# A state-space layer with routed experts: one more state weighted on ScalarE, convolution and skip term seeded, two sets of expert weights

**Profile.** How to read it: one execution, slowest core, us unless ns; L and a number is a source line. 1 busy time by engine, 2 the same in 40 slices (tenths; PEclk the granted TensorE clock), 3 DMA queues, 4 the chain that set the end, 5 groups by cost and what they waited for, 6 DMA issues and landing times. The chain is left out here.

```text
span 2636.2 us, 44811 instructions
## 1 busy us (share of the span) xinstructions
PE 2292.0 (87%) x14442; PEld 1989.8 (75%) x14442; DVE 2350.0 (89%) x3113; ACT 1486.6 (56%) x3049; POOL 2035.6 (77%) x1607
## 2 busy tenths in 40 slices
PE   3968689999999999999999899999998999998665
PEld 2965478888887888878888878888887878886554
DVE  7679899999898999899999989989898998989886
ACT  3850555656656565656655565565556556565442
POOL 3340588888888888888888888888888888888763
PEclk7868789999999999999999999999999999999776
DMA  6315035555555556555555555555555555552541
GB/s 212 105 57 179 29 98 162 165 167 156 156 163 157 156 161 174 158 159 160 149 169 155 163 169 161 156 160 153 160 159 171 159 158 161 150 152 59 94 89 35
DMA packets 271178, 379.24 MB, mean 144 GB/s; under 512 B 21492, under 2 KB 166516, under 8 KB 270948
## 3 DMA queue, kind: packets, MB, share of 16 engines
q1 hardware_dynamic: 240292, 332.26, 40.1%
q0 software_dynamic: 28480, 43.94, 9.7%
q10 hardware_dynamic: 2176, 0.18, 0.1%
HBM read 332.59 MB, written 52.10 MB: 146 GB/s over the span
## 5 line engine op out<-in xcount | busy, mean ns | idle before, releaser
L1138 DVE TENSOR_TENSOR_SCAN h<-DA,carry,h 128x512 f32<-128x512 f32 x600 | 764.7, 1276 | 47.1 <-POOL h L550 24.3
L1364 PE MATMUL HT<-ident,h 128*128 128x128 f32 x2912 | 474.8, 292 | 182.0 <-DVE W L1155 93.9
L1364 PEld LDWEIGHTS HT<-ident,h 128*128 128x128 f32 x2912 | 358.6, 150 | 286.2 <-issue 259.2
L550 POOL TENSOR_TENSOR h<-W,bbc 128x512 f32<-128x512 f32 x300 | 408.9, 1400 | 91.9 <-PE HT L1364 42.9
L550 POOL TENSOR_TENSOR h<-du,bbc 128x512 f32<-128x512 f32 x300 | 408.0, 1414 | 88.2 <-PE HT L1364 50.1
L1138 DVE TENSOR_TENSOR_SCAN W<-DA,carry,W 128x512 f32<-128x512 f32 x296 | 377.3, 1276 | 26.0 <-POOL W L550 13.2
L1155 DVE SCALAR_TENSOR_TENSOR W<-HT,cT,W 128x512 f32<-128x512 f32 x480 | 349.5, 728 | 1.4 <-PE HT L1364 1.3
L1155 DVE SCALAR_TENSOR_TENSOR yT<-HT,cT,yT 128x512 f32<-128x512 f32 x480 | 349.3, 728 | 0.0
L817 ACT ACTIVATE DA<-delta,alog 128x512 f32<-128x512 f32 x448 | 302.2, 685 | 29.5 <-DVE h L1138 18.4
L817 ACT ACTIVATE DA<-W,alog 128x512 f32<-128x512 f32 x448 | 302.1, 685 | 28.6 <-DVE h L1138 19.0
L1423 PE MATMUL G<-W,fill 128*128 128x256 f32 x1080 | 274.3, 400 | 0.0
(11 more groups left out here) (227 smaller groups left out, 4307.2 us busy)
## 6 DMA issues: line engine op xcount, KB each, us to landing
W<-in_w_T_dram SPq DMA_DIRECT2D x405, 512.0 KB
bbc<-b_dram SPq DMA_DIRECT2D x256, 256.0 KB
xraw<-in_x_dram SPq DMA_DIRECT2D x64, 256.0 KB, 2.9
xn_dram<-W SPq DMA_DIRECT2D x8, 1032.0 KB, 14.5
W<-in_x_dram SPq DMA_DIRECT2D x32, 256.0 KB, 6.5
moe_dram<-fill SPq DMA_DIRECT2D x32, 256.0 KB, 3.9
out_dram<-tmpA SPq DMA_DIRECT2D x32, 256.0 KB, 2.1
out_dram<-moe_dram POOLq DMA_DIRECT2D x32, 256.0 KB, 4.4
```

The source lines that it names most:

```text
L550: pool.tensor_tensor(h(g), du_pair[n // 2 % 2][:, k, :], bbc[:, g // 4 % BRING, :], ALU.mult).then_inc(s_dbu, 1)
L1138: i = dve.tensor_tensor_scan(h(g), DA[:, g % 2, :], h(g), carry[:, b, s, k:k + 1], ALU.mult, ALU.add)
L1364: i = pe.transpose(HT[:, g % 2, c * P:(c + 1) * P], src, ident[:, :])
```

**Old kernel.**

- median of 3 runs: 2634.42 us
- the profiled execution: 2637.98 us
- its span: 2636.2 us
- TensorE matmuls: 2292.0 us busy (87%)
- VectorE: 2350.0 us busy (89%)
- ScalarE: 1486.6 us busy (56%)
- GpSimd: 2035.6 us busy (77%)
- DMA: mean 144 GB/s

**Computes.**

```python
xn = layernorm(x)
# branch 1: selective state space, 512 channels, 16 states, 4 taps
xr = xn * rsqrt(mean(xn * xn) + eps) * norm_w
x_s, z = split(xr @ in_proj_w.T)
u = silu(causal_depthwise_conv(x_s, conv_w) + conv_b)
dt, B, C = split(u @ x_proj_w.T)
delta = softplus(dt @ dt_proj_w.T + dt_proj_b)
h_t = exp(delta_t * A) * h_(t-1) + (delta_t * u_t) * B_t      # per channel and state
y_t = sum over states of C_t[s] * h_t[s]
mamba = ((y + u * D_param) * silu(z)) @ out_proj_w.T + xn
# branch 2: 8 experts of width 512, two per token
logits = xn @ gate_w.T          # sparse top-2 with a jitter mask gives two weights per token
moe = sum over the two experts e of weight_e * ((silu(xn @ w1[e].T) * (xn @ w3[e].T)) @ w2[e].T)
out = x + mamba + moe
```

**Modification.** ScalarE also makes the C-weighted term of state 11 (`APART`) of the long blocks, into buffers of its own, and TensorE adds it when it transposes `y` back. The last tap of the convolution with the bias, and the skip term `u * D`, are written into PSUM by ScalarE ahead of the matmuls that accumulate there, and the matmuls with diagonal weights for them are gone. Expert weights have two sets of buffers instead of three; the room holds a fourth group of state buffers, and GpSimd's products are made up to eight units ahead instead of four. One of two token tiles per unit is normalised by VectorE. The routing's maxima come from two reductions over all tokens. Several steps of the unit tables are moved by a unit or two. For the first block, work moves from GpSimd to VectorE and back; for the last, the residual is placed early, the experts' rows are loaded and added by VectorE, and the output matmuls go by half.

```diff
-    AHEAD = 4
-    GROUPS = 3
+    AHEAD = 8
+    GROUPS = 4
...
-    WSLOTS = 3
+    WSLOTS = 2
+    APART = 11
     BRING = 3
-    LEAD = 2
+    LEAD = 3
...
+        h_later = late[:, spot:spot + 4 * 2 * T].rearrange("p (r t) -> p r t", r=4)
+        spot += 4 * 2 * T
+        apart = late[:, spot:spot + 2 * NT * DI].rearrange("p (k d) -> p k d", k=2 * NT)
+        spot += 2 * NT * DI
         yT_late = late[:, spot:spot + 2 * NT * DI].rearrange("p (k d) -> p k d", k=2 * NT)
...
+        def scalar_made(g):
+
+            return state_of(g)[0] == 0 or (is_long(g // U) and state_of(g)[0] == APART)
...
+        product_at = []
+        for g in range(UNITS):
+            first = U * first_of_block(g)
+            at = max(g - (AHEAD if is_long(g // U) else 4), first - 4 + (g - first) // 2 if is_long(g // U) else 0)
+            product_at.append(max(at, product_at[-1] if g else -1) if g > 3 else -1)
...
-        XT_UNITS = (4, 13, 18, 23, 30)
+        XT_UNITS = (3, 13, 19, 23, 30)
...
-        INDEX, GATHER = -5, -4
-        XT, XT_COPY, H1, H3, TANH, A2, MULT, Y, YO, SCATTER = 0, 1, 2, 3, 3, 4, 4, 5, 6, 8
+        INDEX, GATHER = -7, -5
+        XT, XT_COPY, H1, H3, TANH, A2, MULT, Y, YO, SCATTER = 0, 1, 2, 3, 3, 4, 5, 5, 6, 8
...
+                if g == END + 42:
+                    sp.wait_ge(s_sc, 16 * NTILES)
+                    sp.dma_start(xr_late[:, :, :], moe_dram[(NB - 1) * T:NB * T, :].rearrange("(t p) d -> p t d", p=P)).then_inc(s_moe, 16)
...
-            exp_ready(0)
-            w_minus_1(0)
-            correction(0)
-            make_delta(0)
-            make_du(0)
-            for g in range(AHEAD):
+            pool.wait_ge(s_id, 10)
+            pool.wait_ge(s_par, NPAR)
+            for c in range(CH):
+                i = pool.tensor_tensor(cwd[:, c, :, :], ident[:, :].unsqueeze(1).to_broadcast([P, TAPS - 1, P]),
+                                       cw[:, c, 0:TAPS - 1].unsqueeze(2).to_broadcast([P, TAPS - 1, P]), ALU.mult)
+            i.then_inc(s_made, 1)
+            for at, to, by in ((0, R, 0.5), (R, R + NS, 0.25), (R + NS, ROWS, 0.5)):
+                pool.tensor_scalar(xpT[:, :, at:to], xpT[:, :, at:to], by, 0.0, ALU.mult, ALU.add).then_inc(s_made, 1)
+            pool.wait_ge(s_outT, 16)
+            pool.tensor_scalar(outT[:, :, :], outT[:, :, :], 0.5, 0.0, ALU.mult, ALU.add).then_inc(s_made, 1)
+            for g in range(4):
...
-                for q in range(NT * i, NT * i + NT):
+                for q in range(NT * i, NT * i + (NT if i < NPRE else 1)):
...
-                act.copy(src[:, :, :], cb[:, 2 * q:2 * q + 2].unsqueeze(2).to_broadcast([P, 2, T])).then_inc(s_seed, 1)
+                for m in range(2):
+                    c = 2 * q + m
+                    i = act.activation(src[:, m, :], xs[:, c, HALO:HALO + T], ACT.Identity, bias=cb[:, c:c + 1],
+                                       scale=cw[:, c, TAPS - 1:TAPS])
+                i.then_inc(s_seed, 1)
+
+            def seed_y(n, q):
+
+                act.wait_ge(s_z, 2 * n + q + 1)
+                act.wait_ge(s_u, 2 * n + 2)
+                if n == 0 and q == 0:
+                    act.wait_ge(s_prep, NPREP)
+                for m in range(2):
+                    c = 2 * q + m
+                    i = act.activation((FA if q else FB)[:, m, :], u2(n)[:, c, :], ACT.Identity, scale=hdpar[:, c:c + 1])
+                i.then_inc(s_sy, 1)
...
+                if s == APART:
+                    if first_of_block(g) > LONG:
+                        act.wait_ge(s_ymm, 2 * (n - 1))
+                    act.activation(apart[:, k, :], HT[:, g % 2, :], ACT.Identity,
+                                   scale=cT[:, n % 4, k % NT, s:s + 1]).then_inc(s_y0, 1)
+                    return
...
-            residual(NB - 1)
-            result(NB - 1)
...
-                for t in range(TILES):
-                    i = dve.max(top8[:, t, :], lg[:, t, :])
-                link(i)
-                vb = top8[:, :, 0:2].rearrange("p t w -> p w t").unsqueeze(3).to_broadcast(full)
...
+                for w in range(2):
+                    link(dve.tensor_reduce(tops[:, w, :], left, AX.X, ALU.max))
+                    top = tops[:, w, :].unsqueeze(2).to_broadcast(one)
+                    link(dve.tensor_tensor(equal_v[:, w, :].rearrange("p (t e) -> p t e", e=E), left, top, ALU.is_equal))
+                    link(dve.tensor_tensor_scan(count, starts, equal_v[:, w, :], 0.0, ALU.mult, ALU.add))
+                    link(dve.scalar_tensor_tensor(out=onehot_v[:, w, :], in0=count, scalar=1.0, in1=equal_v[:, w, :],
+                                                  op0=ALU.is_equal, op1=ALU.mult))
+                    if w == 0:
+                        link(dve.scalar_tensor_tensor(out=rest, in0=onehot_v[:, 0, :], scalar=-3.0e38,
+                                                      in1=lg[:, :, :].rearrange("p t e -> p (t e)"), op0=ALU.mult, op1=ALU.add))
+                        left = rest.rearrange("p (t e) -> p t e", e=E)
...
+            def normalise_odd(i):
+
+                q = NT * i + 1
+                row = xall[:, q, 0:DM].rearrange("p (a k) -> p k a", k=2)
+                dve.tensor_scalar(row, row, at_col(rstd, q), at_col(nm, q), ALU.mult, ALU.add).then_inc(s_nrmv, 1)
...
+            n = NB - 1
+            dve.wait_ge(s_omm, NT * (n + 1))
+            dve.wait_ge(s_moe, 16)
+            dve.wait_ge(s_mamba, 16 * n)
+            dve.tensor_tensor(res, sums(n), xr_late[:, :, :], ALU.add).then_inc(s_res, 1)
...
-                for k in range(TAPS):
-                    i = pe.matmul(dst, cwd[:, c, k, :], xs[:, c, k:k + T], start=False, stop=(k == TAPS - 1),
+                for k in range(TAPS - 1):
+                    i = pe.matmul(dst, cwd[:, c, k, :], xs[:, c, k:k + T], start=False, stop=(k == TAPS - 2),
                                   skip_group_check=True)
...
-                for m in range(2):
-                    c = 2 * q + m
-                    pe.matmul(dst[:, m, :], dskip[:, c, :], u2(n)[:, c, :], start=(m == 0), stop=False,
-                              skip_group_check=True)
                 for m in range(2):
                     c = 2 * q + m
                     for k in range(NT):
                         i = pe.matmul(dst[:, m, k * P:(k + 1) * P], yT(n, k)[:, c * P:(c + 1) * P], ident[:, :],
                                       start=False, stop=True, skip_group_check=True)
+                        if is_long(n):
+                            i = pe.matmul(dst[:, m, k * P:(k + 1) * P], apart[:, n % 2 * NT + k, c * P:(c + 1) * P],
+                                          ident[:, :], start=False, stop=True, skip_group_check=True)
...
-            for t in range(NT):
-                out_mm(NB - 1, t)
+            n = NB - 1
+            pe.wait_ge(s_oacc, NT * (n + 1))
+            for q in range(2):
+                pe.wait_ge(s_y, 2 * n + q + 1)
+                for t in range(NT):
+                    for c in (2 * q, 2 * q + 1):
+                        i = pe.matmul(sums(n)[:, t, :], zs[:, c, t * P:(t + 1) * P], outT[:, c, :], start=False,
+                                      stop=(c == CH - 1), skip_group_check=True)
+                    if q:
+                        i.then_inc(s_omm, 1)
```

More of the change, by code:

```diff
@@ L131, in build @@
         res = tmpA[:, 2:4, :]
-        xrT_own = sb("xrT", [P, 3, KD, T])
+        xr_late = sb("xr", [P, NT, DM])
+        xrT_own = sb("xrT", [P, 4, KD, T])
         xs = sb("xs", [P, CH, HALO + T])
@@ L310, in tiles_at @@
         def tiles_at(g, stage):
[L312 to L315, removed]
+            return TILE_AT.get(g - stage)
         def fills(i, ring):
             return i // ring + 1
[L320 to L325, removed]
+        FRONT = {"normalise": 5, "transpose": 6, "copy_xT": 7, "xs0": 8, "copy_xs0": 11, "xs1": 10, "copy_xs1": 13,
+                 "conv0": 11, "conv1": 12, "conv2": 13, "conv3": 13, "tanh_u0": 14, "silu_u0": 15, "tanh_u1": 15,
+                 "silu_u1": 16, "x_proj": 17, "copy_xdbc": 18, "store_b": 19, "dt": 19, "abs": 21, "exp": 22, "ln": 23,
+                 "sp0": 24, "sp1": 24, "wm": 23, "corr": 23, "delta": 25, "du": 27, "cT": 24, "copy_cT": 27}
+        BACK = {"z0": -2, "tanh_z0": 0, "silu_z0": 1, "z1": 1, "tanh_z1": 3, "silu_z1": 3, "seed_y0": 2, "y0": 3,
+                "gate_y0": 5, "seed_y1": 4, "y1": 5, "gate_y1": 7, "reload": 5, "oacc": 27, "out0": 27, "out1": 29,
+                "result": 32}
         AT = {(name, n): U * max(n - 2, 0) + at for name, at in FRONT.items() for n in range(1, NB)}
@@ L339, in build @@
[L339 to L343, removed]
+        END = U * (NB - LONG)
@@ L344, in build @@
+        place_at(NB - 1, z0=END + 44, tanh_z0=END + 45, silu_z0=END + 46, z1=END + 47, tanh_z1=END + 48, silu_z1=END + 49, seed_y0=END + 48, seed_y1=END + 51, reload=END + 41, oacc=END + 46)
         LOAD_X = {2: 7, 3: 32, 4: 40}
         LOAD_X.update({n: AT["oacc", n - 5] + 1 for n in range(5, NB)})
```

(55 more changed lines are left out.)

90 lines of the change are left out of this document (39 added, 51 removed).

**Forecast.** VectorE and TensorE together were taken to bound the long blocks. Savings of 63 us there, 12 before them and 8 at the end, less 8 given back, made 75 us off 2634: 2559 us, range 2515 to 2605.

**Effect.** Faster: a run takes 6.2% less time than it did.

The changed kernel takes 2474.91 us (median of 4 runs, 2470.73 to 2480.66) against 2635.89 us: a ratio of 0.9384, 95% interval [0.9352, 0.9416], 161 us less. The forecast was 2559 us with a range of 2515 to 2605.

The account below looks back on a forecast made before the run.

Parts of the forecast that it names:

- VectorE and TensorE bound the long blocks together: Long blocks, four fifths of the time: of 160 us VectorE is busy 147.73 and TensorE 145.16.
- A state moved off VectorE saves 41 us: Long blocks: one state of sixteen leaves VectorE, four adds of 729 ns per pair, 2.9 us, 41 us over 14 pairs.
- TensorE "gains a little too and doesn't hold the saving back": TensorE, per pair: sixteen matmuls near 380 ns go and sixteen smaller transposing ones come; a little gain.
- Look-ahead and the later multiply take some idle time: Long blocks: products eight units ahead and a later gating multiply cut VectorE's idle time; 4.5 us per pair including the state.
- The way to the other side: ScalarE's late eviction, longer seeds or two expert-weight sets hold TensorE over 5.5 us per pair; near 2645 us; slower 0.04.
- Opening 12 us, end 8 us, 8 given back: Outside the long blocks: 12 us saved before them, 8 us at the end, some 8 us lost to reshuffling and ScalarE waits.

**Why the prediction was right in direction and fell short in size.**

**What caused the gain.** The long blocks are the 14 pairs of token blocks, 2115 of the 2636 us before and 1987 after; a unit is one state's step in a quarter of a pair. Neither engine sets the pace there alone: VectorE and TensorE wait for each other, unit by unit, in program order. Two things took 128 us out of them. TensorE got less to do: the fourth tap and the skip term came from ScalarE as seeds. With these 224 matmuls of the long blocks (and the 32 outside them) put back, and the one buffer moved that makes room for their weights, the kernel took 2559.9 us, 85 us more than the 2474.9 us of the changed kernel; with the seeds as the only change to the kernel before it took 2594.5 us, 45 us less. And the steps were spread so that fewer of them met in one unit: with the expert tiles' steps put back alone it took 2570.0 us (95 more), of which the gating multiply, moved by one unit, carries 70 (2544.6 us); with the products four units ahead instead of eight, 2536.1 us (61 more); with the blocks' front and back steps at their old units, 2565.8 us (91 more). Units longer than 2.7 us fell from 220 to 113 of 895, while as many as before (454) stayed near VectorE's floor of 1.83 us.

**Which terms of the sum failed.** The prediction took 63 us off the long blocks and a net 12 us elsewhere; the traces show 128 and 39 us. Three terms for the long blocks were wrong, each told below: the state moved off VectorE was put at 41 us and costs 15; TensorE's account was put near nothing and its seeds alone bring 45 to 85; and the new order of the work was put at 22 us, where parts of it cost 61, 70 and 91 us when they are taken back.

**VectorE and TensorE bound the long blocks together.** Right, and it is the reading that carries the whole result: they were busy 1940 and 1944 of 2115 us. The prediction didn't follow it through.

**A state moved off VectorE saves 41 us.** This step failed: it saves nothing. With state 11 given back to VectorE the changed kernel was 15 us faster (2459.6 us). VectorE was then busy 34.5 us more in the long blocks, but it waited 41 us less for ScalarE's decays (30.6 against 71.8 us): with the four adds of a pair gone, 2.9 us, it stands three times before a scan whose decay isn't ready, 2.7 us together. And TensorE was busy 49.5 us less, as the term that ScalarE makes has to be brought in by 224 more matmuls of 0.22 us. What an engine saves was priced; whether its next operation would be ready, and the price on its equally busy neighbour, were not. How much of the 15 us belongs to either stays open.

**TensorE "gains a little too and doesn't hold the saving back".** This step failed too: the seeds were given no term of their own. The two changes behind it were far from alike, 87 us of TensorE off for the seeds and 50 us on for the state. Netting them inside one engine hid that the seeds alone bring 45 us in the kernel before and 85 in the changed one. The Trainium skill, in "Perfetto Trace Analysis", section "Identifying the Most-Contended Engine", takes the engine with the highest occupancy as the most contended, judges TensorE's headroom by its use of the peak rate and by its weight loads, and says to optimize the most contended engine first. By the weight loads VectorE (92%) came ahead of TensorE (1709 of 2115 us, 81%) in the kernel before. Here the measurement differs and decides: giving one state's work back to VectorE and taking its matmuls from TensorE made the kernel 15 us faster.

**Look-ahead and the later multiply take some idle time: 4.5 us per pair with the state's 2.9, so 1.6 for these, 22 us in all.** The mechanism was right and the size was far off: a pair fell by 9.1 us, and these parts cost 61 and 70 us when taken back. It was sized by VectorE's own idle time, in which the 14.8 us "ahead of these scans" are the one row of scans alone; both rows have 22.7 us of 640. But a wait of VectorE holds the add behind it, and this holds `HT` and TensorE: with the multiply back in its old unit VectorE waits 75 us before it and TensorE 155 us for the adds that free `HT`, against 11 and 41 us in the changed kernel. The later multiply has a price too, which the prediction didn't name: TensorE now waits 53 us for it ahead of every fifth tile's token transposes, which use the same buffer (7 us with the multiply back), and that is half of the idle time that TensorE has left. "PSUM — Partial Sum Buffer" of the Trainium skill, section "Engine vs sequencer instructions", calls the queues of ScalarE, VectorE and GpSimd strictly first in, first out. The trace with the multiply back agrees: after VectorE has waited 2.15 us for w3's matmuls, the add that frees `HT` starts only at 1303.43, behind the multiply at 1301.04, and TensorE has waited 2.87 us for it.

**The moved front and back steps** had no term of their own. At their old units they cost 91 us in the changed kernel, where decays come late (146 us of waits against 72). The run tells what the old places cost with the new work, not what the new places bring alone; that is open.

**The way to the other side: ScalarE's program order, its longer seeds or two sets of expert weights hold TensorE.** No wait of TensorE for ScalarE or for the weights shows in its long blocks, and the time is far from 2645 us. (77 us of stalls on top of 2559 us would be 2636, not 2645.) But ScalarE's program order did have a cost, on VectorE: its wait for the decays rose from 35 to 72 us, and fell to 31 with the extra state given back. It was covered by the wait for GpSimd, which fell from 37.5 to 1.2 us. For gathered tokens TensorE waited 5.2 us, 10.1 before. Two sets against three were not tried alone.

**Opening 12 us, end 8 us, 8 given back.** All of this was undersized. Measured by the traces: 20.8 and 18.5 us, and no loss shows. From 50 to 150 us TensorE is busy 92.38 us instead of 82.60 and VectorE 86.86 instead of 64.99, and the routing's maxima begin at 154 instead of 170 us. At the end 12.8 of the 18.5 us lie behind the last C-weighted add, which is now followed by 9.2 us instead of 21.9: the output matmuls go by half and don't wait for a residual, and the store isn't followed by an accumulating DMA. Neither part was tried by itself.

**What to carry to other kernels.**

When two engines are both busy over nine tenths and share a small ring of buffers, price every moved operation on both of them; an operation taken off one and paid on the other can lose, however busy the first looks, and what it saves can come back as a wait for a third. Look at the distances between the same step of neighbouring units rather than at means: the floor tells which engine is bound there, the tail shows where steps meet, and moving a step by one unit can be worth as much as removing work. An idle time in an in-order queue costs more than its own length when what stands behind it frees a buffer of the other busy engine, and parts found one by one don't add up.

**What the runs showed that was not expected.**

- The gain of one and the same removal of work, 256 matmuls of TensorE, was 45 us in the old order and 85 us in the new one.
- One operation of 0.68 us that stands one unit earlier, 135 times, costs 70 us, with no instruction added to any engine: 0.5 us each.
- The records of the GpSimd products for the scans are longer in the changed kernel, 1515 to 1596 ns in the mean, against 1400 to 1414 ns before, but their busy time is 1.35 us each against 1.36, so these records overlap and no product is slower. With the look-ahead back at four the means are as long, 1466 to 1629 ns, so the look-ahead is not the cause.
- The multiply that was moved one unit later leaves every fifth expert tile's transposes waiting, up to 2.1 us each; no run tried other starting units with it.
